# Multi-query attention with two heads to a step, three score products and low queries on VectorE

### Which function is being tuned?

```python
x = x + _L0_attn_ref(_layernorm(x), Wq, Wkv, Wo, norm_w, norm_b, out_norm_w, out_norm_b)

xn = layer_norm(x, norm_w, norm_b)
q = xn @ Wq                                   # 8 heads of 64
kv = xn @ Wkv
k, v = (kv[..., :DIM_HEAD], kv[..., DIM_HEAD:])
q = q.reshape(b, n, HEADS, DIM_HEAD).transpose(0, 2, 1, 3) * SCALE
attn = softmax(einsum('bhid,bjd->bhij', q, k), axis=-1)
out = einsum('bhij,bjd->bhid', attn, v)
out = out.transpose(0, 2, 1, 3).reshape(b, n, INNER) @ Wo
return layer_norm(out, out_norm_w, out_norm_b)
```

### Which lines change?

Two heads, a pair, now share a step, one in the partitions 0 to 63 and one in 64 to 127. The query product of a pair is formed once. ScalarE casts it to `q_hi`, VectorE subtracts to get `q_lo`. A head's scores are three products over 64 partitions (low by high, high by low, high by high), alternating between the two heads, which write to banks of their own; there are four score banks. ScalarE makes all copies of the transposes and that of the output rows. GpSimd scales the second half of every odd head. The value products lag by two pairs, the output work by two batches, and `xT` and `oT` have two buffers. The load of X is in five parts.

```diff
-WEIGHTS = {... "awq": AH * P, ...}
+WEIGHTS = {... "awq": AH * AD, ...}
...
-Q_SLOTS = {3: 0, 5: 1, 6: 2, 7: 3}
-PAIR_SLOTS = {4: (0, 0), 6: (0, 1), 0: (-1, 2), 2: (-1, 3)}
+LOADS = 5
+LOAD_BATCHES = (1, 3, 4, 4, 4)
+QUERY_SLOTS = {2: (1, 0), 3: (1, 1), 0: (0, 2), 1: (0, 3)}
...
-        q_all = [sb(f"q_all{n}", [AD, 2 * SEQ]) for n in range(2)]
-        qst = [sb(f"qst{n}", [P, AH * SEQ], F32R) for n in range(2)]
+        q_hi = sb("q_hi", [P, PAIRS, SEQ], F32R)
+        q_lo = sb("q_lo", [P, PAIRS, SEQ], F32R)
...
-        oT = sb("oT", [P, PAIRS, SEQ])
+        oT = [sb(f"oT{n}", [P, PAIRS, SEQ]) for n in range(2)]
...
-        sp_ = [pb(f"s{n}") for n in range(2)]
+        sp_ = [[pb(f"s{n}{m}") for m in range(2)] for n in range(2)]
         ptp = pb("ptp")
-        ovp = [pb(f"ov{n}") for n in range(2)]
-        qp = [pb(f"q{n}") for n in range(2)]
+        ovp = pb("ov")
+        qp = pb("q")
...
+        def last_pair(i, j):
+            return (i, j - 1) if j else (i - 1, PAIRS - 1)
+        def value_pair(i, j):
+            return (i, j - 2) if j >= 2 else (i - 1, j + PAIRS - 2)
...
+            def last_probabilities(b, p):
+                h = 2 * p + 1
...
+                pool.wait_ge(S.rec[1], count0)
+                pool.tensor_scalar(pr[:, h % PR4, 1, :], pr[:, h % PR4, 1, :], recs[:, h, 1:2], None, ALU.mult)\
+                    .then_inc(S.pn_last, 1)
-            def lower_queries(b, p, buf):
...
             def iteration(i, par):
+                for j in range(PAIRS):
+                    if j == 1 and ok(i - 2):
+                        out_factors(i - 2)
+                    if j == 2 and ok(i + 2):
+                        row_factors(i + 2)
+                    if j == 3 and ok(i - 2):
                         finish(i - 2)
+                    if ok(i):
+                        last_probabilities(i, j)
...
+            def take_transposes(b, p, m):
+                act.wait_ge(S.pt_full[m], due(np_(b, p)))
+                act.wait_ge(S.ov_full, due(np_(b, p) - 2))
+                act.activation(pt[:, (2 * p + m) % PR4, :, :].rearrange("p t q -> p (t q)"), ptp[:, :], ACT.Copy)\
+                    .then_inc(S.pt_sb[m], 1)
+            def upper_queries(b, p):
+                act.wait_ge(S.q_ready, due(np_(b, p)))
+                for m in range(2):
+                    act.wait_ge(S.s_full[m], due(np_(b - 1, p)))
+                act.activation(q_hi[:, p, :], qp[:, 0:SEQ], ACT.Copy).then_inc(S.q_hi, 1)
...
+                for j in range(PAIRS):
+                    if j == 0 and ok(i - 2):
+                        take_output(i - 2)
+                    if j == 1 and ok(i + 1):
+                        take_input(i + 1, 1 - par)
+                    if j == 2 and ok(i + 1):
+                        take_keys(i + 1, 1 - par)
+                    b, p = last_pair(i, j)
+                    if ok(b):
+                        take_transposes(b, p, 0)
+                    off, q = QUERY_SLOTS[j]
+                    if ok(i + off):
+                        upper_queries(i + off, q)
+                    for m in range(2):
+                        if ok(i):
+                            exponentials(i, j, m)
+                    if ok(b):
+                        take_transposes(b, p, 1)
+                    b, p = value_pair(i, j)
+                    if ok(b):
+                        take_pair(b, p, par if j >= 2 else 1 - par)
...
+            def lower_queries(b, p):
+                dve.wait_ge(S.q_hi, due(np_(b, p)))
+                dve.tensor_tensor(q_lo[:, p, :], qp[:, 0:SEQ], q_hi[:, p, :].bitcast(F32), ALU.subtract).then_inc(S.q, 1)
+            def probabilities(b, p, m):
+                h = 2 * p + m
+                dve.wait_ge(S.exp[m], due(np_(b, p)))
+                dve.reciprocal(recs[:, h, :], sums[:, h, :]).then_inc(S.rec[m], 1)
+                dve.wait_ge(S.rec[m], due(np_(b, p)))
+                for t in range(KT - m):
...
+                for j in range(PAIRS):
+                    for m in range(2):
+                        if ok(i):
+                            maximum(i, j, m)
+                    off, q = QUERY_SLOTS[j]
+                    if ok(i + off):
+                        lower_queries(i + off, q)
+                    if j == 2 and ok(i + 1):
+                        lower_keys(i + 1, 1 - par)
+                    for m in range(2):
+                        if ok(i):
+                            probabilities(i, j, m)
+                    if j == 0 and ok(i - 2):
+                        out_rows(i - 2)
+                    if j == 1 and ok(i + 2):
+                        row_stats(i + 2)
+                    if j == 2 and ok(i - 2):
+                        out_norm(i - 2)
+                    if j == 3 and ok(i + 2):
                         norm_rows(i + 2)
...
+            def scores(b, p, buf):
+                pe.wait_ge(S.q, due(np_(b, p)))
+                if p == 0:
                     pe.wait_ge(S.taken["kv"], due(n(b)))
+                for m in range(2):
+                    pe.wait_ge(S.exp[m], due(np_(b, p) - 2))
                 for t in range(KT):
+                    for r, (q, k) in enumerate(((q_lo, k_hi[buf]), (q_hi, k_lo[buf]), (q_hi, k_hi[buf]))):
+                        for m in range(2):
+                            rows = slice(AD * m, AD * (m + 1))
+                            ins = pe.matmul(sp_[p % 2][m][:, t * SEQ:(t + 1) * SEQ], q[rows, p, t * P:(t + 1) * P],
+                                            k[rows, :], start=(t == 0 and r == 0), stop=(t == KT - 1 and r == 2),
+                                            skip_group_check=True)
...
+            def transposes(b, p, m):
+                h = 2 * p + m
+                pe.wait_ge(S.pn[m], due(np_(b, p)))
+                if m:
+                    pe.wait_ge(S.pn_last, due(np_(b, p)))
+                    pe.wait_ge(S.pt_sb[0], due(np_(b, p)))
+                else:
+                    pe.wait_ge(S.pt_sb[1], due(np_(b, p) - 1))
...
+            def queries(b, p, buf):
+                pe.wait_ge(S.taken["xt"], due(n(b)))
+                pe.wait_ge(S.q, due(np_(b, p) - 1))
+                pe.matmul(qp[:, 0:SEQ], T.awq[:, p * P:(p + 1) * P], xT[buf][:, :], start=True, stop=True)\
+                    .then_inc(S.q_ready, 1)
...
+                for j in range(PAIRS):
                     if ok(i):
+                        scores(i, j, par)
+                    b, p = last_pair(i, j)
+                    if ok(b):
+                        transposes(b, p, 0)
+                    off, q = QUERY_SLOTS[j]
+                    if ok(i + off):
+                        queries(i + off, q, (par + off) % 2)
+                    c, v = value_pair(i, j)
+                    if ok(c):
+                        value_products(c, v, par if j >= 2 else 1 - par)
+                    if ok(b):
+                        transposes(b, p, 1)
+                    if j == 0 and ok(i + 1):
+                        turn_input(i + 1)
+                    if j == 1 and ok(i + 1):
+                        keys_and_values(i + 1, 1 - par)
+                    if j >= 2 and ok(i - 1):
+                        output(i - 1, j - 2, 1 - par)
```

More of the change, by code:

```diff
@@ L1153 @@
 PR4 = 4
-PT_LAG = 2
-LOADS = 4
-LOADED_FOR = ((0,), (1, 2, 3))
-Q_SLOTS = {3: 0, 5: 1, 6: 2, 7: 3}
-PAIR_SLOTS = {4: (0, 0), 6: (0, 1), 0: (-1, 2), 2: (-1, 3)}
-MULTI_MISC = {0: ("xt", 1), 2: ("kv", 1), 4: ("wo", -1)}
-MISC_ORDER = [MULTI_MISC[s] for s in sorted(MULTI_MISC)]
+LOADS = 5
+LOAD_BATCHES = (1, 3, 4, 4, 4)
+QUERY_SLOTS = {2: (1, 0), 3: (1, 1), 0: (0, 2), 1: (0, 3)}
+MISC_ORDER = (("xt", 1), ("kv", 1), ("wo", -1))
 class MqaSems:
@@ L1181, in __init__ @@
         self.q = sem("mqa_q")
[L1183 to L1192, removed]
+        self.s_full = [sem(f"mqa_s_full{m}") for m in range(2)]
+        self.mx = [sem(f"mqa_mx{m}") for m in range(2)]
+        self.exp = [sem(f"mqa_exp{m}") for m in range(2)]
+        self.pt_full = [sem(f"mqa_pt_full{m}") for m in range(2)]
+        self.pt_sb = [sem(f"mqa_pt_sb{m}") for m in range(2)]
+        self.ov_full = sem("mqa_ov_full")
+        self.ov_sb = sem("mqa_ov_sb")
+        self.rec = [sem(f"mqa_rec{m}") for m in range(2)]
+        self.pn = [sem(f"mqa_pn{m}") for m in range(2)]
+        self.pn_last = sem("mqa_pn_last")
         self.o_bn = sem("mqa_o_bn")
@@ L1217, in mqa_phase @@
         xn = sb("xn", [P, KT, D])
-        xT = sb("xT", [D, SEQ])
+        xT = [sb(f"xT{n}", [D, SEQ]) for n in range(2)]
         k_hi = [sb(f"k_hi{n}", [P, SEQ], F32R) for n in range(2)]
@@ L1253, in n, with np_ @@
             return b + 1
-        def nh(b, h):
-            return b * (AH // 2) + (h // 2 + 1)
-        def nq(b, p):
+        def np_(b, p):
             return b * PAIRS + (p + 1)
[L1262 to L1275, removed]
         def run(eng, iteration):
@@ L1338, in finish @@
                 at = cols(b * SEQ, SEQ)
```

(125 more changed lines are left out.)

105 lines of the change are left out of this document (22 added, 83 removed).

### What does the profiler show before the change?

How to read it: one execution, slowest core, us unless ns; L and a number is a source line. 1 busy time by engine, 2 the same in 40 slices (tenths; PEclk the granted TensorE clock), 3 DMA queues, 4 the chain that set the end, 5 groups by cost and what they waited for, 6 DMA issues and landing times. The chain is left out here.

```text
span 1334.2 us, 27733 instructions
## 1 busy us (share of the span) xinstructions
PE 1114.5 (84%) x8968; PEld 793.7 (59%) x8968; DVE 861.2 (65%) x2332; ACT 689.0 (52%) x1877; POOL 718.7 (54%) x1269
## 2 busy tenths in 40 slices
PE   3899999999739928888989889479999999982995
PEld 2566666666527717676767667346666666651674
DVE  4677677777324427999898998356877777732343
ACT  4256555566512207777777777224756556651221
POOL 6467767775514433434353443345777777652254
PEclk9689889989759969999999999756999899965998
DMA  5343342332144530000000000022232332301561
GB/s 143 89 113 117 94 127 69 74 84 59 39 174 171 205 83 5 1 1 0 0 0 0 0 1 1 0 64 66 67 91 59 78 91 62 88 27 69 213 224 68
DMA packets 52313, 97.29 MB, mean 73 GB/s; under 512 B 5664, under 2 KB 35816, under 8 KB 52192
## 3 DMA queue, kind: packets, MB, share of 16 engines
q1 hardware_dynamic: 45280, 77.53, 20.9%
q0 software_dynamic: 6912, 18.24, 3.7%
HBM read 36.49 MB, written 25.03 MB: 46 GB/s over the span
## 5 line engine op out<-in xcount | busy, mean ns | idle before, releaser
L502 ACT ACTIVATE mla_pr<-mla_st 128x512 f32<-128x512 f32 x384 | 207.4, 592 | 167.8 <-PE mla_st L840 167.4
L661 DVE TENSOR_REDUCE mla_mx<-mla_mxp 128x2 f32<-128x512 f32 (+1 forms) x384 | 246.5, 683 | 71.6 <-PE mla_mxp L864 68.6
L433 POOL TENSOR_SCALAR_AFFINE_SELECT mla_pr<-mla_pr 128x256 f32<-128x256 f32 (+1 forms) x384 | 180.3, 485 | 139.4 <-ACT mla_pr L502 134.4
L852 PE MATMUL mla_mxp<-neg,ident_bf 128*128 128x256 bf16 (+1 forms) x384 | 113.7, 349 | 20.1 <-DVE mla_mx L661 19.2
L1373 ACT ACTIVATE mqa_pr<-mqa_s,mqa_nmax 128x256 f32<-128x256 f32 x256 | 118.5, 472 | 12.9 <-DVE mqa_nmax L1457 11.7
L864 PE MATMUL mla_mxp<-stack 60*128 60x256 f32 (+1 forms) x1024 | 120.9, 340 | 0.0
L886 PE MATMUL mla_ov<-mla_pr,va 128*32 128x256 f32 (+1 forms) x2048 | 113.6, 370 | 4.5 <-POOL mla_pr L433 4.4
L864 PEld LDWEIGHTS mla_mxp<-stack 60*128 60x128 f32 x1024 | 82.8, 214 | 56.3 <-issue 48.4
L1466 DVE TENSOR_SCALAR mqa_pr<-mqa_pr,mqa_recs 128x256 f32<-128x256 f32 x256 | 112.1, 479 | 4.5
L1550 PE MATMUL mqa_ptp<-ident,mqa_pr 128*128 128x128 f32 x512 | 81.1, 281 | 36.8 <-DVE mqa_pt L1297 31.3
L840 PE MATMUL mla_st<-stack 62*128 62x256 f32 (+1 forms) x1024 | 101.2, 300 | 6.3 <-ACT mla_pr L502 6.3
(11 more groups left out here) (183 smaller groups left out, 2514.0 us busy)
## 6 DMA issues: line engine op xcount, KB each, us to landing
stack<-mla_parts SPq DMA_DIRECT2D x128, 256.0 KB, 4.5
moe_rows<-sorted_rows SPq DMA_DIRECT2D x22, 784.0 KB, 4.5
moe_w<-in_experts SPq DMA_DIRECT2D x22, 578.0 KB, 5.5
sorted_rows<-spare SPq DMA_DIRECT2D x8, 784.0 KB, 3.5
X<-middle SPq DMA_DIRECT2D x4, 512.0 KB, 6.0
sorted_rows<-mla_rows,mla_pos POOLq DMA_INDIRECT x64, 2.7
weights<-in_weights SPq DMA_DIRECT2D x1, 867.5 KB, 11.1
middle<-moe_o,moe_rows POOLq DMA_INDIRECT x44, 3.3
```

The source lines that it names most:

```text
L433: ins = pool.affine_select(out=view, in_=view, compare_op=ALU.is_ge, fill=0.0, base=0, pattern=[[0, heads], [1, P]], channel_multiplier=-1)
L502: act.activation(pr[:, 2 * v + half, :], st[half][:, :], ACT.Exp, scale=MSCALE)\
L661: dve.tensor_reduce(mx[b % 2][:, t, half * HH + h:half * HH + h + heads], heads_of(mxp[half], v), AX.X, ALU.max, negate=True).then_inc(S.m ...
L852: pe.matmul(heads_of(mxp[half], v)[:, :, t * P:(t + 1) * P], T.ident_bf[:, :], T.neg[:, 0:heads, :], start=True, stop=False, skip_group_ch ...
```

### What were the times without the change?

| | |
|---|---|
| median of three runs | 1317.56 us |
| the profiled execution's own time | 1335.96 us |
| its span | 1334.2 us, 27733 instructions |
| TensorE, matmuls | 1114.5 us (84%) |
| VectorE | 861.2 us (65%) |
| GpSimd | 718.7 us (54%) |
| ScalarE | 689.0 us (52%) |
| granted clock | 0.881 of full in the mean, 1.00 from 562 to 780 us |

### What happened to the run time?

Change in run time: -4.2%.

The changed kernel takes 1265.1 us, the median of four runs (1262.27 to 1267.32), against 1321.2 us for the kernel before on the same chip (four runs, 1315.38 to 1326.54). The ratio is 0.9575 with a 95% interval from 0.9522 to 0.9628: 56 us less, 4.3%.

The account below looks back on a forecast made before the run. VectorE was taken to bound the attention stage, with three engines level afterwards. From 1317.6 us, 48 us less over 16 batches (3.0 us each) plus 2 us at the end gave 1272 us, range 1247 to 1296 us in 8 of 10.

Parts of the forecast that it names:

- VectorE set the pace: Attention stage before the change: VectorE's groups sum to 333 us for 16 batches, 20.8 us of a 21.3 us batch.
- VectorE's sum, 16.3 us a batch: Attention stage after the change: VectorE's work without the moved copies and scalings, with low queries added and scalings at 350 ns.
- TensorE, 15.1 us side by side and 17.8 us if not: Attention stage, TensorE per batch: 15.1 us if the partition halves' products overlap, about 17.8 us if one after another.
- Three engines level, waiting for each other, 18.3 us a batch: Attention stage after: VectorE, ScalarE and TensorE near 16 to 18 us, in order; 18.3 us a batch with some waiting.
- ScalarE's term, near 16.4 us: Attention stage, ScalarE per batch after dropping casts and copies and taking on transposes, query casts and an output copy.
- The starting point, 21.3 us a batch: Attention stage before: 45 maxima start in 120 us, eight to a batch, so a batch takes 21.3 us.
- The later output, 2 us more at the end: End of the attention stage: output trails by two batches instead of one, put at 2 us more.
- The other side, a pair's round trip of over 5.4 us: Attention stage: TensorE stalls on ScalarE's copies, 22 us a batch, 1331 us in all; slower by over 1% given 0.04.

### Why was the prediction right, and where its terms were off?

The time came out at 1265 us where 1272 us, from 1247 to 1296 us, was forecast; the direction and the size were right, and so was the main step, that VectorE set the pace and its relief would free the stage. The main cause of the 56 us is that TensorE no longer waits for VectorE and has a shorter sequence of its own: it now runs that sequence nearly without a stop, 17.0 us for a batch of eight heads where 20.7 us had been needed. In a window of 120 us its matmuls were idle for 14.0 us before and for 1.7 us after, 2.5 and 0.2 us a batch. The sequence itself got about 1.7 us a batch shorter, by rows shown below, since each query product is formed once instead of twice. The two, 2.3 and 1.7 us, make 4.0 of the 4.2 us by which a batch of that window got shorter (120 us for 5.6 batches before, for 7 after). That TensorE sets the time after the change is shown by a run: with both heads' score products in the same half of the partitions, so that they ran one after another, and all else as in the changed kernel, the stage gave back 40 of its 60 us (309.8 instead of 269.3 us from first to last maximum; 1309 us in all). How the 60 us divide between the waits and the query products is an estimate from rows; no run changed the query products alone.

**VectorE set the pace before: right, but its relief alone was not the gain.** TensorE waited for VectorE's scalings for 17.4 us and for its copies for 12.4 us (in part the same time) in a window of 120 us, and VectorE was busy for 110 of them. Taking away GpSimd's long subtractions from the old kernel, and with them only the slowdown of VectorE beside them, made it 26 us faster (1293.4 against 1319.0 us). But taking the copies of transposes off VectorE in the old kernel, with or without the subtractions, left it at 1319.9 and 1322.0 us, although VectorE was then busy for 97.8 and 83.0 us of 120. In the old order, one head at a time, the copies in series with the exponentials on ScalarE cost as much as VectorE won. That ring is read from waits (ScalarE 23.1 us for transposes, VectorE 14.1 us for scores) and was not isolated any further.

**VectorE's sum, 16.3 us a batch: near, and the sum's own terms were nearer.** Its groups add up to 251.4 us for 16 batches, 15.7 us. The forecast's terms (20.8 us, less 2.74 for the copies, 3.46 for sixteen scalings of 479 ns against twelve of 350, and 0.42 for the output copy, plus 1.66 for low queries) make 15.8 us and not 16.3. Low queries took 421 ns (415 forecast), the scaling 356 ns (350 forecast). The shortening of the scaling is real: beside GpSimd's 1.27 us subtraction two of them took 1.57 us, alone 0.62 us. The Trainium skill, GPSIMD Engine Reference, Specifications, states that GpSimd shares its SBUF interfaces with VectorE, with contention for VectorE's two-port modes and for two SBUF inputs; the trace agrees that the two slow each other (1.57 against 0.62 us), but does not show in which mode VectorE ran.

**TensorE, 15.1 us side by side and 17.8 us if not: the worth of the overlap was right, and what both sums share was some 1.8 us too small.** Measured were 17.0 us a batch and, with both heads in the same half, 19.5 us (309.8 x 8 / 127): 2.5 us between them where 2.7 us were forecast. The products do start in twos. In the changed kernel's timeline (start, us, engine, line) each row of scores has both heads in it:

```profile
641.95 0.39 PE L1514 MATMUL mqa_s<-mqa_k_hi,mqa_q_lo 64*128 64x256 f32 x2
...
642.17 0.28 PE L1514 MATMUL mqa_s<-mqa_k_lo,mqa_q_hi 64*128 64x256 f32 x2
...
642.29 0.28 PE L1514 MATMUL mqa_s<-mqa_k_hi,mqa_q_hi 64*128 64x256 f32 x2
...
643.59 0.60 PE L1537 MATMUL mqa_q<-mqa_xT,weights 128*128 128x256 f32 x2
...
644.12 1.08 PE L1546 MATMUL mqa_ov<-mqa_pt,mqa_vals 128*64 128x256 f32 x8
...
645.14 0.66 PE L1531 MATMUL mqa_ptp<-ident,mqa_pr 128*128 128x128 f32 x4
...
645.63 0.60 PE L1560 MATMUL mqa_misc<-mqa_xT,weights 128*128 128x256 f32 x2
...
646.06 0.55 PE L1562 MATMUL mqa_misc<-weights,mqa_xT 128*128 128x64 f32 x4
...
646.55 0.39 PE L1514 MATMUL mqa_s<-mqa_k_hi,mqa_q_lo 64*128 64x256 f32 x2
...
647.45 0.66 PE L1531 MATMUL mqa_ptp<-ident,mqa_pr 128*128 128x128 f32 x4
...
647.95 0.60 PE L1537 MATMUL mqa_q<-mqa_xT,weights 128*128 128x256 f32 x2
```

The same in the kernel before: transposes, scores of one head, query products of two heads, then transposes and scores of the next head:

```profile
643.15 0.66 PE L1550 MATMUL mqa_ptp<-ident,mqa_pr 128*128 128x128 f32 x4
...
644.12 1.02 PE L1603 MATMUL mqa_q<-mqa_xT,weights 128*128 128x256 f32 x4
...
644.98 0.60 PE L1550 MATMUL mqa_ptp<-ident,mqa_pr 128*128 128x128 f32 x4
...
645.89 1.03 PE L1603 MATMUL mqa_q<-mqa_xT,weights 128*128 128x256 f32 x4
...
646.85 1.08 PE L1561 MATMUL mqa_ov<-mqa_pt,mqa_vals 128*64 128x256 f32 x8
```

From start to start the twelve score products of a pair take 0.90 us (646.55 to 647.45); in one half they took 1.63 us. Against the kernel before, however, they save nothing: transposes and scores of two heads took 0.97 and 0.91 us there, 1.88 us together, and take 0.90, 0.50 and 0.49 us now, 1.89 us. The overlap made three products a head as cheap as two had been. The saving is in the query products, 0.86 us for two heads before (644.12 to 644.98) and half of that after (two products of this shape take 0.43 us, 645.63 to 646.06): 1.7 us for the four pairs of a batch.

A part of the 1.8 us that the forecast lacked stands where the shape of the products changes. Query products followed by the value products, 128 by 64 instead of 128 by 128, take 0.10 us longer than when the shape stays (0.96 against 0.86 us before, 0.53 against 0.43 us after), and the score products take 0.18 us more than their six steps of 0.12 us. That is 0.28 us a pair, 1.1 us a batch; the forecast does not itemize its sum, so the rest stays open. The Trainium skill, TensorEngine Tiling (Array Packing), Key Properties, says that tiles work independently and in parallel, and that a change of tiling mode drains TensorE. By that rule both the twos and the lost tenths are to be expected; the trace agrees, with 0.12 us for two products and 0.10 us lost ahead of the value products. That these losses are such drains was not tested apart.

**Three engines level, waiting for each other, 18.3 us a batch: wrong as to who paces, and 1.3 us too much.** There was hardly any mutual waiting to hold TensorE up: it waits 1.7 us in 120 for another engine. VectorE and ScalarE have slack, 101.4 and 104.5 us busy of 120. ScalarE's term, near 16.4 us, was too high: 104.5 us for the seven batches of the window are 14.9 us each. Runs bear the slack out for VectorE: with GpSimd's scalings given back to VectorE the changed kernel took 1262.5 us, and with a useless subtraction on GpSimd in the old place, which slowed VectorE's scalings from 355 to 423 ns, 1260.8 us. Neither differs from 1265 us. The slack is not large: with the even heads' copies given back to VectorE, 2.7 us a batch, it was busy for 111.3 us and the kernel took 1277.4 us, 12 us more. All of VectorE's relief taken back together in the new order was not tried. That the forecast came within 7 us is in part luck: an allowance for waiting that hardly came stood in for a TensorE term that was 1.9 us too small.

**The starting point, 21.3 us a batch, was 0.6 us too high.** It came from 45 maxima counted in 120 us in the middle of the stage; over the whole stage a batch took 20.7 us. This error and the 18.3 us, which was 1.3 us too much, offset each other in part: a saving of 3.0 us a batch was forecast, 3.8 us was found, 60 us in the stage where 48 us were expected.

**The later output, 2 us more at the end: nearly nothing.** From the last maximum to the end of the last sum into X it took 15.0 us before and 15.3 us after.

**The other side, a pair's round trip of over 5.4 us: it did not come.** A pair takes 4.2 us. Four score banks have a part in that, but a small one: with two banks the changed kernel took 1274.4 us, 9 us more.

### What carries over to other kernels?

Before forecasting from the busiest engine, ask what the next one needs by itself, with what it loses between groups of products: here VectorE's relief opened the way, and how far the time fell was set by TensorE's sequence, 17.0 us a batch where the forecast's sum gave 15.1 us. A relief is worth something only where the relieved engine paces: slowdown beside GpSimd cost the old kernel 26 us, and a smaller one of the same kind cost the new kernel nothing. Two independent products over 64 partitions, put in different halves, cost TensorE the time of one, 0.90 us for the twelve of a pair of heads instead of 1.63 us; so three such products a head took no longer than two over 128 partitions had, and the doubled query products could go. Compare a new sequence with the old one from start to start, and not by the number of products: it shows what was saved and what was only kept.

### What was not expected of the hardware?

- Products of the two halves overlapped even when the program had three of one half before three of the other: they still started in twos, 8 to 23 ns apart, and the time was the same (1264.7 us). Interleaving them in the program was not needed here.
- GpSimd took 1013 ns to scale 256 elements in each of 128 partitions, an operation with one tensor and a factor for each partition, and 727 to 730 ns for those of two tensors of the same size.
- Where products of 128 by 64 followed those of 128 by 128, TensorE lost 0.10 us, in both kernels. The weight loads show idle gaps of 0.33 us at the same place, 9.3 us of the 120 in the changed kernel, but the matmuls ahead of them are still running then, so the gaps overstate the loss.
